# A chain of eight transformer sub-layers on one core: headed attentions merged with their norms, weights fetched a stage ahead, statistics taken tile by tile

## The diff under test

- In the quantised feed-forward and in both headed attentions VectorE takes the statistics and moments of each output tile in the loop that writes it. GpSimd forms the reciprocal deviation with a power of -0.5 (per tile in the quantised feed-forward; in groups of four at the start of the feed-forward between norms). The next stage starts with the norming.
- The `layer_norm` stages of both headed attentions are gone. Norming, transposes and evacuation stand inside `headed_cross_attention`, in four groups of four tiles, with keys, values and queries between them; scores of tile 0 come after the second of four groups of queries. The values are evacuated by ScalarE and finished by GpSimd.
- The weights of the first headed attention are fetched in the quantised feed-forward; those of the feed-forward between norms and of self-attention's projections are fetched in the headed attention, ahead of the fourth tile of its bias.
- x is read back in four transfers with a semaphore each. The end of the routed layer does not wait for them; the statistics behind it do, quarter by quarter.
- `add_to` of the last headed attention is gone: GpSimd adds `bo` to x inside the attention. A small activation at the start of a stage brings its function's table.

```diff
--- before.py
+++ after.py
...
             for t in range(NT):
+                if arrivals is not None and t % 4 == 0:
+                    dve.wait_ge(arrivals[t // 4], 16 * core.reloads)
                 dve.bn_stats(stats[:, t, :], src[:, t, :]).then_inc(stats_done, 1)
...
+        @block.sync
+        def _(sp):
+            fetch(sp)
...
+            pool.memset(core.half[:], -0.5).then_inc(half_set, 1)
+            pool.wait_ge(half_set, 1)
+            for t in range(NT):
+                pool.wait_ge(out_moments, t + 1)
+                pool.tensor_scalar(core.rstd[:, t:t + 1], core.moments[:, t, 1:2], EPS, None, ALU.add).then_inc(eps_done, 1)
+                pool.wait_ge(eps_done, t + 1)
+                pool.tensor_tensor(core.rstd[:, t:t + 1], core.rstd[:, t:t + 1], core.half[:], ALU.pow)
...
                 dve.scalar_tensor_tensor(x[:, t, :], ps[:, 4 + t % 4, 0:D], hs[:, 3:4], x[:, t, :], ALU.mult, ALU.add).then_inc(y_sb, 1)
+                dve.wait_ge(y_sb, t + 1)
+                dve.bn_stats(core.stats[:, t, :], x[:, t, :]).then_inc(out_stats, 1)
+                dve.wait_ge(out_stats, t + 1)
+                dve.bn_aggr(core.moments[:, t, :], core.stats[:, t, :]).then_inc(out_moments, 1)
...
+def headed_cross_attention(core, name, w, out, bias=None, arrivals=None, fetch=None):
...
         @block.sync
         def _(sp):
-            w.wait(sp)
             if bias is not None:
                 for t in range(NT):
+                    if t == 3:
+                        fetch(sp)
                     if t >= 3:
                         sp.wait_ge(s_sb, t - 2)
                     sp.dma_start(bt[:, t % 3, :, :], bias[t]).then_inc(bias_in[t % 3], 16)
...
             pool.memset(v_main[:], 0.0).then_inc(zeros_done, 1)
+            pool.wait_ge(zeros_done, 1)
+            if arrivals is not None:
+                for g in range(NCH):
+                    own = slice(4 * g, 4 * g + 4)
+                    pool.wait_ge(moments_done, 4 * g + 4)
+                    pool.tensor_scalar(rstd[:, own], moments[:, own, 1], EPS, None, ALU.add).then_inc(eps_done, 1)
+                    pool.wait_ge(eps_done, g + 1)
+                    pool.tensor_tensor(rstd[:, own], rstd[:, own], half[:].broadcast_to([P, 4]), ALU.pow).then_inc(rstd_done, 1)
+                pool.wait_ge(rstd_done, NCH)
+            w.wait(pool)
+            for b in range(BATCH):
+                pool.wait_ge(v_raw, 3 * b + 3)
+                if b:
+                    pool.wait_ge(v_sb, 3 if projection_bias else 1)
+                if projection_bias:
+                    for h in range(2):
+                        rows = slice(h * MAIN, (h + 1) * MAIN)
+                        own = v_main[rows, b, :, h, :]
+                        pool.tensor_tensor(own, own, bv_bc[rows].rearrange("p (j h d) -> p j h d", h=2, d=DK)[:, :, h, :], ALU.add).then_inc(v_sb, 1)
+                        pool.wait_ge(v_sb, 3 * b + h + 1)
+                    own = v_rest[:, b].rearrange("p g h d -> p (g h d)")
+                    pool.tensor_tensor(own, own, bv_bc[0:8 * REST], ALU.add).then_inc(v_summed, 1)
+                    pool.wait_ge(v_summed, b + 1)
+                own = v_rest[:, b]
+                pool.tensor_tensor(own, own, rest_of[:].unsqueeze(1).unsqueeze(3).broadcast_to([8 * REST, 2, 8, DK]), ALU.mult).then_inc(v_sb, 1)
+            if projection_bias:
+                pool.wait_ge(normed, NT)
+                pool.wait_ge(v_sb, 3 * BATCH)
+                pool.tensor_tensor(out[:], out[:], w["bo"][:].unsqueeze(1).broadcast_to([P, NT, D]), ALU.add).then_inc(biased, 1)
...
-            w.wait(dve)
...
-            dve.wait_ge(kv_mm, 1)
...
-            dve.wait_ge(kv_mm, 2)
-            dve.wait_ge(zeros_done, 1)
...
-                        link(dve.tensor_tensor(v_main[rows, b, :, h, :], v,
-                                               bv_bc[rows].rearrange("p (j h d) -> p j h d", h=2, d=DK)[:, :, h, :], ALU.add))
...
-            dve.sem_inc(v_sb, 1)
+            def block_keys():
+                w.wait(dve)
...
+            def limits():
+                if bias is None:
+                    link(dve.tensor_scalar(bt[:], mt[:], -3e38, 3e38, ALU.mult, ALU.add))
+                    link(dve.scalar_tensor_tensor(bt[:], mt[:], NEG, bt[:], ALU.mult, ALU.add))
+
+            def normed_tokens(g):
+                if arrivals is not None:
+                    dve.wait_ge(rstd_done, g + 1)
+                for t in range(4 * g, 4 * g + 4):
+                    dve.tensor_scalar(xn[:, t, :], x[:, t, :], moments[:, t, 0:1], rstd[:, t:t + 1], ALU.subtract, ALU.mult).then_inc(normed, 1)
+
+            def tokens_turned(g):
+                dve.wait_ge(xT_mm, 2 * g + 2)
+                dve.tensor_copy(xnT[:, 1, g * CH:(g + 1) * CH], ps[:, 5, :]).then_inc(xT_dve, 1)
+
+            def statistics(g):
+                for t in range(4 * g, 4 * g + 4):
+                    if t % 4 == 0:
+                        dve.wait_ge(arrivals[g], 16 * core.reloads)
+                    dve.bn_stats(stats[:, t, :], x[:, t, :]).then_inc(stats_done, 1)
+                for t in range(4 * g, 4 * g + 4):
+                    dve.wait_ge(stats_done, t + 1)
+                    dve.bn_aggr(moments[:, t, :], stats[:, t, :]).then_inc(moments_done, 1)
 
...
+            def output_statistics(t):
+                dve.wait_ge(y_sb, t + 1)
+                dve.bn_stats(stats[:, t, :], out[:, t, :]).then_inc(out_stats, 1)
+
+            def output_moments(t):
+                dve.wait_ge(out_stats, t + 1)
+                dve.bn_aggr(moments[:, t, :], stats[:, t, :])
+
+            if arrivals is not None:
+                for g in range(NCH):
+                    statistics(g)
+            normed_tokens(0)
+            normed_tokens(1)
+            tokens_turned(0)
+            normed_tokens(2)
+            block_keys()
+            tokens_turned(1)
+            limits()
+            normed_tokens(3)
+            tokens_turned(2)
             scores(0)
             maxima(0)
+            tokens_turned(3)
             scores(1)
             maxima(1)
+            if projection_bias:
+                dve.wait_ge(biased, 1)
+            dve.wait_ge(normed, NT)
             for t in range(NT):
                 if t + 2 < NT:
                     scores(t + 2)
@@ -791,22 +903,54 @@
                     normalise(t - 1)
                 if t + 2 < NT:
                     maxima(t + 2)
+                if t >= 2:
+                    output_statistics(t - 2)
                 reciprocals(t)
+                if t >= 2:
+                    output_moments(t - 2)
                 if t:
                     add_projection(t - 1)
             normalise(NT - 1)
+            output_statistics(NT - 2)
+            output_moments(NT - 2)
             add_projection(NT - 1)
+            output_statistics(NT - 1)
+            output_moments(NT - 1)
...
+            def tokens_turned(g):
+                act.wait_ge(xT_mm, 2 * g + 1)
+                act.copy(xnT[:, 0, g * CH:(g + 1) * CH], ps[:, 4, :]).then_inc(xT_act, 1)
+
+            def queries(c):
+                for k in range(KD):
+                    act.wait_ge(q_mm, KD * c + k + 1)
+                    out_, in_ = qT[:, k, c * CH:(c + 1) * CH], ps[:, 6 + k, :]
+                    if projection_bias:
+                        act.activation(out_, in_, ACT.Identity, bias=bqT[:, k:k + 1]).then_inc(q_sb, 1)
+                    else:
+                        act.copy(out_, in_).then_inc(q_sb, 1)
+
+            def values(b):
+                act.wait_ge(kv_mm, 2 + b)
+                act.wait_ge(zeros_done, 1)
+                for h in range(2):
+                    rows = slice(h * MAIN, (h + 1) * MAIN)
+                    act.copy(v_main[rows, b, :, h, :], ps[rows, 2 + b, 0:D].rearrange("p (j h d) -> p j h d", h=2, d=DK)[:, :, h, :]).then_inc(v_raw, 1)
+                act.copy(v_rest[:, b].rearrange("p g h d -> p (g h d)"), ps[0:8 * REST, 2 + b, D:2 * D]).then_inc(v_raw, 1)
+
+            act.activation(warm[:], half[:], ACT.Exp)
+            tokens_turned(0)
             w.wait(act)
-            for n in range(KD * NCH):
-                act.wait_ge(q_mm, n + 1)
-                out_, in_ = qT[:, n // NCH, (n % NCH) * CH:(n % NCH + 1) * CH], ps[:, 4 + n % 4, :]
-                if projection_bias:
-                    act.activation(out_, in_, ACT.Identity, bias=bqT[:, n // NCH:n // NCH + 1]).then_inc(q_sb, 1)
-                else:
-                    act.copy(out_, in_).then_inc(q_sb, 1)
+            values(0)
+            tokens_turned(1)
+            values(1)
+            queries(0)
+            tokens_turned(2)
+            queries(1)
+            tokens_turned(3)
+            queries(2)
...
             exponential(0)
+            queries(3)
...
-            w.wait(pe)
...
-            mm.then_inc(kv_mm, 1)
-            pe.wait_ge(ctx_done, 2 * KD)
...
-            mm.then_inc(kv_mm, 1)
-            for n in range(KD * NCH):
```

(165 more changed lines are left out.)

158 lines of the change are left out of this document (87 added, 71 removed).

## The computation

```python
x = x + L0_xattn(_layernorm(x), ctx)             # softmax over queries
x = x + L0_ffn(_layernorm(x))                    # quantised feed-forward
x = x + L1_xattn(_layernorm(x), ctx, bias)       # 16 heads of 16, then its own feed-forward:
    # q, k, v = split(x_q @ Wq.T), split(ctx @ Wk.T), split(ctx @ Wv.T)
    # p = softmax(q k^T / sqrt(16) + bias);  y = x_q + (p v) @ Wo.T
    # y = y + gelu(layer_norm(y, g1, be1) @ W1.T + b1) @ W2.T + b2;  return layer_norm(y, g2, be2)
x = x + L1_ffn(_layernorm(x))                    # self-attention, then top-2 of 8 experts
x = x + L2_xattn(_layernorm(x), ctx, mask)       # one head, no projections
x = x + L2_ffn(_layernorm(x))                    # experts above a threshold
x = x + L3_xattn(_layernorm(x), ctx, mask)       # 16 heads, projections with biases bq, bk, bv, bo
x = x + L3_ffn(_layernorm(x))                    # top-1 of 8 experts
```

## The kernel as it stood

| | us |
|---|---|
| median of three runs | 2422.97 |
| the profiled execution | 2419.87 |
| span in its profile | 2418.1 |
| last output tile of the quantised feed-forward written | 185.38 |
| first instruction of the first headed attention's own stage | 201.44 |
| last output tile of that attention written | 315.54 |
| whole x ordered back from DRAM: before the plain attention, before the last headed one | 1392.38, 2057.61 |
| first statistics behind each of these | 1400.96, 2066.41 |
| last evacuation of the norm of the last headed attention ended | 2081.88 |
| its own stage's first instruction | 2089.76 |

### One profiled run, no edit

One profiled execution on the slowest core, in us unless ns is written; L12 is line 12 of the kernel. 1 busy time (PEld: TensorE's weight loads), 2 busy tenths in 40 slices (PEclk: granted clock), 3 DMA queues, 4 the chain that ended last, 5 costly groups with the idle time before them and its releaser, 6 DMA issues. The chain is left out here.

```text
span 2418.1 us, 39195 instructions
## 1 busy us (share of the span) xinstructions
PE 1988.0 (82%) x12377; PEld 1455.3 (60%) x12378; DVE 1102.4 (46%) x2487; ACT 898.6 (37%) x1899; POOL 680.7 (28%) x679
## 2 busy tenths in 40 slices
PE   6797959855999999528999854799999997497698
PEld 5475636522233232327999843799999997365697
DVE  6855733535777775343223256322222221476221
ACT  2403622133777777202333310233333332163122
POOL 0102943301000000043444302344443432084243
PEclk9798979986999999858999965899999999698899
DMA  4002310023111110281222119122222221204621
GB/s 147 1 1 91 96 57 1 7 79 95 34 51 35 51 35 18 85 283 27 34 35 34 26 51 348 26 36 35 32 35 36 35 33 23 61 1 167 206 34 25
DMA packets 125316, 151.55 MB, mean 63 GB/s; under 512 B 27468, under 2 KB 105648, under 8 KB 125088
## 3 DMA queue, kind: packets, MB, share of 16 engines
q1 hardware_dynamic: 78351, 103.71, 13.4%
q0 software_dynamic: 24288, 31.81, 8.3%
q10 hardware_dynamic: 22578, 14.76, 2.1%
HBM read 114.63 MB, written 37.36 MB: 63 GB/s over the span
## 5 line engine op out<-in xcount | busy, mean ns | idle before, releaser
L1514 PE MATMUL banks<-m_rowsT,x_normT 128*128 128x128 f32 x4032 | 480.6, 278 | 12.4 <-issue 7.8
L1514 PEld LDWEIGHTS banks<-m_rowsT,x_normT 128*128 128x128 f32 x4032 | 470.1, 195 | 29.5 <-issue 11.6
L1523 PE MATMUL banks<-m_w,m_hT 128*128 x2016 | 462.3, 383 | 7.3 <-ACT m_hT L1781 5.6
L1523 PEld LDWEIGHTS banks<-m_w,m_hT 128*128 128x128 f32 x2016 | 375.3, 191 | 57.7 <-issue 8.5
L1791 ACT ACTIVATE m_y<-banks,m_weight 128x256 f32<-128x256 f32 x126 | 59.8, 475 | 637.7 <-PE banks L1526 532.3
L2195 ACT ACTIVATE sh_pT<-banks 128x1024 f32<-128x1024 f32 x256 | 250.8, 1023 | 26.6 <-PE banks L2154 26.5
L1781 ACT ACTIVATE m_hT<-banks,m_bias 128x128 f32<-128x128 f32 x848 | 230.3, 387 | 79.9 <-PE banks L1514 75.5
L2219 DVE TENSOR_REDUCE sh_mhalf<-banks 128x1 f32<-128x512 f32 x308 | 194.3, 684 | 35.3 <-PE banks L2103 35.3
L1449 POOL DMA_INDIRECT scratch_acc<-m_y,m_row_ids x106 | 168.2, 1587 | 118.6 <-ACT m_y L1791 75.4
L1709 DVE TENSOR_SCALAR m_bias<-m_b 128x8 f32 x108 | 22.0, 204 | 390.5 <-ACT m_hT L1781 390.5
L1706 DVE TENSOR_SCALAR x_normT<-m_w 128x2048 f32 x129 | 158.4, 1228 | 75.7 <-issue 71.9
(11 more groups left out here) (359 smaller groups left out, 2697.6 us busy)
## 6 DMA issues: line engine op xcount, KB each, us to landing
m_w<-L_W SPq DMA_DIRECT2D x32, 1024.0 KB, 16.0
m_w<-L1f_W SPq DMA_DIRECT2D x16, 1024.0 KB, 13.6
a_bt<-bias SPq DMA_DIRECT2D x16, 616.0 KB, 3.8
scratch_parts<-sp_part SPq DMA_DIRECT2D x48, 128.0 KB, 1.9
sh_ks<-scratch_parts SPq DMA_DIRECT2D x96, 64.0 KB, 2.3
scratch_rows<-x_norm ACTq DMA_DIRECT2D x3, 2048.0 KB
sh_qs<-scratch_parts SPq DMA_DIRECT2D x90, 64.0 KB, 2.4
scratch_acc<-x_resid ACTq DMA_DIRECT2D x2, 2048.0 KB, 17.8
```

The costliest lines, as they stand in the source:

```text
L1514: mm = pe.matmul(ps[:, H_BANK[u] + f // 4, f % 4 * P:(f % 4 + 1) * P], w1_tile[:, u, k, f * P:(f + 1) * P], rowsT[:, u, k, :], start=(k == ...
L1523: mm = pe.matmul(ps[:, Y_BANK[u], 0:D], hT[:, u, f, :], w2_sb[:, bass.ds(e, 1), f, :], start=(f == 0), stop=(f == FB - 1 and b2 is None))
```

## Forecast, written ahead of the run

Where the change acts, stage boundaries were taken to set the time, other engines standing while VectorE norms or late loads land. Sum: 2423 - 14 - 23 - 4 - 22 = 2360 us; likeliest 2361, range 2344 to 2381.

## On the chip

New time over old: 0.9718, so faster.

The kernel after takes 2352.76 us, the median of four runs (2351.05 to 2355.41), against 2423.07 (2415.36 to 2423.81) for the kernel before in four runs: a ratio of 0.9718 with the interval [0.9696, 0.9739], so 2.8% faster. The profiled execution took 2352.45 us.

A forecast was written before the change was run, and what follows sets the result against it.

The forecast's parts named there:

- First headed attention: First headed attention: norming starts near 187, 25.5 us of TensorE work carry the stage, tile loop starts near 215; saves 14.
- Entry of the feed-forward: Feed-forward between norms, start: weights and statistics in advance leave about 2 us before the first tile is normed; 23 saved.
- First reload: Reload before the plain attention: statistics follow the quarters of x instead of the whole; 4 us saved.
- Last headed attention with its reload: Last headed attention and its reload: norming can start near 2069, loop near 2098 instead of 2120; 22 us saved.
- the bias on GpSimd: Last headed attention: the bias moves to GpSimd, estimated at 7.5 us there, mostly below TensorE.
- No cost in the loops: Attention loops: VectorE gets about 0.4 us more per tile against 1.30 us idle in a 5.31 us tile; no cost.
- The feared slower case: Attention loops: statistics ahead of the reciprocals stretch each of 32 tiles by over 2.2 us, making 2430; slower 0.02.

## Review

### Why the prediction was nearly right, and what it missed

**Outcome and cause.** The forecast was 2361 us and the kernel took 2352.76, a gain of 70.3 us (63 to 74 by the interval of the ratio, so the 62 or 63 forecast lie at its lower edge). Its main cause is that idle time at four stage boundaries is gone: by the two traces 59.6 of the 67.4 us between the spans lie there, 15.6 in the first headed attention, 22.6 at the entry of the feed-forward behind it, 1.9 at the first reload and 19.5 from the second reload through the last headed attention. The forecast for these places was 63.

**First headed attention, 14 forecast, 15.6 measured.** The forecast had norming start 2 us behind the last output tile (it did, 2.0) and TensorE's transposes, keys, values and queries carry the stage. The transposes of the first tile's exponentials, which open the loop, started at 216.0, forecast 215. With the statistics alone taken at the attention's start again the stretch took 13.4 us more, but only 4.7 of that were statistics; 8.7 were a wait for GpSimd that this arrangement brought with it. So about 5 of the 15.6 us come from statistics in the tail. By subtraction 8.3 come from the merged, interleaved stage ahead of the loop; these were not tried alone. The last 2.5 lie in the loop of 16 tiles, which the change was not expected to shorten: in the old kernel TensorE's mean clock there was 0.95 of full speed, in the new one 1.00, and a second profile of the old code in this place gave 85.3 us for the loop instead of 86.7 (84.1 in the new kernel). That the total came out 1.6 above the forecast is thus luck with the clock.

**Entry of the feed-forward, 23 forecast, 22.6 measured: right.** The forecast left about 2 us once weights and statistics are there in advance; 2.8 were left. With only the thirteen weight loads put back behind the attention the first tile was normed 15.4 us behind the last output tile instead of 2.8, and the kernel took 2363.87 us. That makes 12.6 us for the loads and 10.0 for statistics and powers. Issued inside the attention's loop the loads cost the loop nothing (114.6 us with them, 114.7 without).

**First reload, 4 forecast, 1.9 measured: this step failed.** It had the statistics follow the quarters of x as they land, and put the end of the stage before at nothing. The first quarter was there 3.9 us after the reads were issued, but the stage behind the routed layer began only after 6.7 us, because the engines' meeting at the stage's end came last. By then two quarters had landed, the other two landed before VectorE came to them, and the statistics ran for 5.32 us without a wait. So 2.8 us were lost to the boundary itself. At the second reload the boundary came 4.2 us after the issue, just as the first quarter landed, and the same quarters were worth 4.6 us (8.8 to 4.2). These 6.7 and 4.2 us are the same in all five profiles with four reads; why the two boundaries differ stays open. With one transfer and the wait put back, the issue-to-statistics times went back to 8.6 and 8.7 us, and the kernel took 2361.18 us.

**Last headed attention with its reload, 22 forecast, 19.5 measured: right in kind, 2.5 too much.** With this attention alone in three stages again it took 17.0 us more from first statistics to last tile, and the kernel 2367.85 us. Most of the 2.5 is the clock in the profiled execution: with the same instructions the attention took 125.8 us there and 124.0 and 123.9 in two other profiles, whose loops had the full clock throughout. With 124.0 the two stretches together give 21.3. One term was mis-sized: the bias on GpSimd, estimated at 7.5 us and put mostly beneath TensorE's work, measured 8.86 (4.42 on VectorE before) and ended at 2042.78, 2.7 us after the first tile's maxima, which GpSimd had to subtract next. Little of these 2.7 us reached the end: the second step between the scores of two tiles took 6.3 us here and 5.2 in the first attention, which has no such bias. That the bias costs about 1 us is read from the timelines and was not tried alone.

**No cost in the loops: right.** The forecast set 0.4 us more of VectorE per tile against 1.30 us idle. The tile stayed at 5.31 us and the idle time fell to 0.92. Two more statistics per tile still left 5.31, with 0.26 idle; six more in the last attention made its tile 6.33 us instead of 5.38 and cost that attention 15.6. The feared slower case, a longer cycle in all 32 tiles, needs far more work than the change put there.

**The term that the sum did not have: TensorE's clock in code that nobody touched.** The four places gave 3.4 us less than forecast (59.6 against 63), and all stretches outside them together took 7.8 us less, where the forecast had nothing; in these two profiles that is why the kernel came out faster than forecast and not slower. The 7.8 are the net of changes both ways. The end of the plain attention took 6.3 us less and the second routed layer 9.9 less, the first routed layer 3.8 more and the last one 4.2 more. The clearest is the end of the plain attention, 18.2 us before and 11.8 after: in both kernels the clock falls to 0.5 of full speed where TensorE waits for the exponentials, and in the kernel before it does not come back while the last 32 matmuls run (13.86 us instead of 7.52). With that wait filled with 44 transposes and nothing else changed, the kernel before kept the full clock there, the stretch took 9.7 us, and the whole gained 0.3% (ratio 0.9972 [0.9956, 0.9988]). The Trainium skill, "TensorE: Matmul & The Clock Gate", section "What's actually happening", has the same two levels, 1.2 and 2.4 GHz; the profiles agree, with 0.50 and 1.00 of full speed. What decides whether the clock comes back stays open. In all six profiles that hold the changed code the stretch took 11.1 to 12.3 us, also with the long reload of 8.6 us ahead of it, so the shorter reload is not what did it; other parts of the change were not tried for it, and of the unfilled old code there is one profile. The rest of the 7.8 us is no finding about the change: with the same instructions over the eight profiles the second routed layer took from 599.6 to 610.5 us and the first from 381.6 to 385.6 (each from its first statistics to the issue of the reload), and the last from 210.8 to 215.2. All untouched stretches together took 2104.4 us in the old kernel's profile and from 2096.2 to 2103.8 in the six with changed code.

### What to carry to other kernels

At a stage boundary, list everything between the last output tile and the next stage's first work, and price each item where it stands alone: statistics taken with the tile that makes them, and loads issued a stage ahead, were free inside a loop with 1.3 us of slack per tile and cost 10.0 and 12.6 us at the boundary. Splitting a transfer pays only down to the next thing that holds the consumer's start, here the end of the stage, so read first when that comes. Leave room in the range for TensorE's clock in the untouched code behind every shift of work, and look at the granted clock of busy windows before a gain there is put down to the change.

### What the runs showed of the hardware that was not expected

- TensorE's clock can stay at its lower level under steady work. In the kernel before TensorE was busy in every one of the windows from 1432 to 1444, and the clock stood at 0.50 in all of them. In the kernel after the same 32 matmuls were at 1.00 from about 1398 on.
- GpSimd can stand long with nothing to wait for that the profile shows. With the statistics moved to the attention's start it had its input at 189.83 and began at 201.79, after 11.52 us of idle time that the profile calls "issue". From 190 to 201.8 the DMA engines were busy at a share of 0.95, with 3.3 MB of weights for the next stages and the first bias tiles. A link between the two was only argued and not tried. The Trainium skill, "Runtime: NRT & Kernel Launch", section "Instruction fetch mechanics", says that instructions are themselves fetched by DMA and that a jump to code outside the current window has to wait for its fetch. No run here shows such a wait: the only packet of instructions between 186 and 206 (8192 bytes) had landed by 194.43, 7.4 us before GpSimd began, so the cause stays open.
- A power on GpSimd costs 0.57 to 1.00 us for one value per partition, 1.04 to 1.27 us for four and 2.95 us for sixteen. Four groups of four cost more in sum than one of sixteen, but the first group is there after 1.05 us.
